# Mamba-2 layer with a mixture-of-LoRA feed-forward: the order of work within even and odd steps changed on VectorE, ScalarE and TensorE

## The chip, the cores and the metric

One core of a Trainium2 chip runs the whole program. The metric is device time in microseconds (us) of one execution. The times below are shown as the median of several runs, and the profile is one further execution with its own time. Engines are named as in the profile: PE is TensorE (PEld its weight loads), DVE is VectorE, ACT is ScalarE, POOL is GpSimd, SP is the engine that issues all DMAs here.

## The reference

Input x is 2 x 512 x 512 (two sequences, 512 tokens, width 512), float32. The part that matters is the Mamba-2 block on layer-normed x, added to x, followed by a small feed-forward (base product plus LoRA experts picked by a router):

```python
proj = hidden_states @ in_proj_w.T                  # gate 8192, hBC 8192 + 2048, dt 128
hBC = silu(causal_conv4(hBC) + conv_b)              # 4 taps per channel along time
hs, B, C = split(hBC);  dt = softplus(dt + dt_bias) # 128 heads of 64 channels, 8 groups of B and C
X = hs * dt
Y_diag = ((C @ B.T) * exp(segsum(A * dt))) @ X      # inside a chunk of 128 tokens
states = (B * decay).T @ X                          # one per chunk
new_state[c] = chunk_decay[c] * new_state[c-1] + states[c]
Y_off = C @ new_state[c-1] * exp(A_cs)              # from the chunks before
y = Y_diag + Y_off + D * hs
xg = y * silu(gate)
out = (xg * rsqrt(mean(xg^2 over a group) + eps) * norm_weight) @ out_proj_w.T
```

## The kernel before

The two sequences are worked one after the other (`b` = 0, 1). Each has a short stage for B and C (`bc_steps`) and then the long loop, `steps`, over 64 tiles of 128 channels (two heads each). All five engines run through the same list of steps, each with its own program, and meet by semaphores only (`done(engine, name, i)` waits until event `name` of tile `i` has come). There is no scheduler: within a step an engine does what its `step` function says, in the order in which it is written. At most one order is possible per engine, so an instruction that waits holds up all that stand behind it on that engine.

In step k, seven tiles are in work at different ages: `tq` = k+4 (weights), `tp` = k+3 (projection of hs), `ta` = k+2 (convolution, projection of the gate), `tx` = k+1 (x times dt, mask products), `tb` = k (state), `ty` = k-1 (y and gate), `tc` = k-2 (output product). A step is called even or odd after `tb.n`. The pieces of one step:

- PE: in odd steps `y_diag(ty, bank_b)` and `y_diag(tb, bank_d)` (L1116, both tiles of a pair); transposes of `hs` into `bank_c` (L996); `project_input` (chunk states into `bank_b`, L1107); `project_out` (L1140 to L1142); `project_state` (Y_off into `bank_b`, L1125), which waits for the carries; `project_gate(ta)` into `bank_c` and `project_hs(tp)` into `bank_a` (L987, 12 matmuls each). `project_hs` waits until the three taps of `ta` have read `bank_a`.
- DVE: in odd steps two `skip` (L817: y1 = hs x D + Y_diag, for `ty` and `tb`); y's sum (L841: y1 + y2); the gate product (L848: yg); `tap` 1 to 3 of the convolution (L759, reading `bank_a` from PSUM and `u`); `carry` 1 and 2 (L801, four small instructions, the running state over chunks); the low part of yg (L874: `y_split`); two `mix` (L823: fall x g_res into `m_t`); Y_off times its decay (L897: y2, from PSUM and `sdo`); two scans (L811: `fall`).
- ACT: `u` (L534, tap 0 out of `bank_a`), x times dt (L550, eight instructions), the copy of the first chunk's state (L571), `x_dec` (six), `wo_split` (L584), the high part of yg (L587), silu of `hs` (L597) and of the gate (L600: `sg`), the square of yg (L612), the rounding of the next weights (L528: `whi`).
- POOL: the low part of the weights (L373: `wlo`, after `whi` and after `project_hs` of the step before), the low part of the output weights (L392: `wo_split`), the sum of squares (L407: `sqacc`).

Every eighth step ends a group: PE then also sums the squares, and DVE adds `acc` to `xacc` (L696).

Of the kernel before, what the change touches and what calls it, by code (L numbers as in the profile page):

```python
# [7 lines left out]
ACT = mybir.ActivationFunctionType  # L8
# [3 lines left out]
P = 128  # L12


def preln_mamba2_moe_kernel(nc, x_d, wmain_d, wbc_d, wdt_d, par_d, bcpar_d, head_d, wo_d,
# [28 lines left out]
    with ExitStack() as ctx:  # L44
# [370 lines left out]
        def _(act):  # L415
# [43 lines left out]
            for b in range(NB):  # L459
# [76 lines left out]

                def feed_columns(t):

                    x_high(b + 1, t)
                    if b + 1 == NB and t < 2:  # L540
                        done(act, "w_lo", (b + 1) * NTILE - 1)
                        x_full(0, t)
# [11 lines left out]
                def step(tq, tp, ta, tx, tb, ty, tc):  # L554
                    if ta and ta.n >= 1:

                        done(act, "silu", ta.i - 1)
                        first_tap(ta)
                    if tx:

                        if tx.n == 0:
                            act.wait_ge(s["dt_tables"], b * 2 + 2)
                            act.wait_ge(s["dt_v"], b * 10 + 10)
                        done(act, "tr_pe", tx.i)
                        by_head(x_dt[:, tx.q], dt_tok, tx, NT).then_inc(s["x_dt_done"], 1)
                    if tb and not tx:
                        feed_columns(1)
                    if tb:

                        done(act, "state_pe", tb.i)  # L570
                        v.activation(state[:, 0, :], bank_b[:, 0:P], ACT.Copy).then_inc(s["state_first"], 1)  # L571
# [8 lines left out]
                    if ty:  # L580

                        act.wait_ge(s[f"wo_in{ty.q}"], (ty.pair + 1) * 16)
                        done(act, "out_pe", ty.i - 2)
                        v.activation(wo_split[:, ty.q, 0], woraw[:, ty.q, :], ACT.Copy).then_inc(s["wo_hi"], 1)  # L584

                        done(act, "y_gated", ty.i)
                        v.activation(y_split[:, ty.q, 0], yg[:], ACT.Copy,  # L587
                                     scale=par[:, ty.n, NORMW:NORMW + 1]).then_inc(s["y_hi"], 1)
                    if ta:
# [7 lines left out]
                        v.activation(hs[:, ta.third, :], u[:], ACT.Silu).then_inc(s["silu"], 1)  # L597

                        done(act, "gate_pe", ta.i)
                        v.activation(sg[:, ta.third, :], bank_c[:], ACT.Silu).then_inc(s["sgate"], 1)  # L600
# [4 lines left out]
                    if ty:  # L605
# [5 lines left out]
                        else:  # L611
                            v.activation(sq[:], yg[:], ACT.Square).then_inc(s["y_sq"], 1)  # L612
                    if ty and not tb and b + 1 == NB:
                        x_full(0, 2)
                        x_full(0, 3)
# [25 lines left out]
        def _(dve):  # L641
# [73 lines left out]
            for b in range(NB):  # L715
# [110 lines left out]
                def step(tq, tp, ta, tx, tb, ty, tc):  # L826
# [8 lines left out]
                    if tb and tb.n % 2:  # L835
                        skip(ty, bank_b)
                        skip(tb, bank_d)
                    if ty:
# [23 lines left out]
                    if conv:  # L862
                        tap(ta, 1)
                    if tb:
                        carry(tb, 1)
                        carry(tb, 2)
                    if tb and not ta:
                        x_low(b + 1, 0 if tx else 1)
                    if conv:
                        tap(ta, 2)  # L870
                        tap(ta, 3)
# [13 lines left out]
                    if tc and tc.g == NG - 1:  # L885
                        done(dve, "ssq_pe", tc.group)
                        v.tensor_scalar(ms[:], bank_d[:, 0:NT], 1.0 / (NG * P), EPS, ALU.mult, ALU.add)\
                            .then_inc(s["ms_done"], 1)
                    if tx and tx.n >= 2:
                        mix(tx, 0)  # L890
                        mix(tx, 1)
# [87 lines left out]
        def _(pe):  # L979
# [52 lines left out]
            for b in range(NB):  # L1032
# [121 lines left out]
                def step(tq, tp, ta, tx, tb, ty, tc):  # L1154
# [44 lines left out]
                    if ty and not tb:  # L1199
# [4 lines left out]
                        else:  # L1204
                            pe.wait_ge(s["small_in"], 32)
                            project_small(0, 0)
                    if ta and ta.n:
# [6 lines left out]
                    if tp:  # L1214
# [124 lines left out]
```

## Time and profile before

| | |
|---|---|
| median of 3 runs | 1826.11 us (1826.06 to 1827.46) |
| the profiled execution | 1827.73 us, span 1826.0 us |
| PE busy | 1671.0 us (92%) |
| DVE busy | 1592.3 us (87%) |
| ACT, POOL busy | 1089.2 us (60%), 764.0 us (42%) |
| mean granted PE clock | 0.97 of full speed |

The span is the time from the first to the last instruction of the profiled execution; the 1.7 us around it are not in the trace. A busy share near 90% on two engines at once says that they work side by side and that each still waits somewhere; where, only the rows by time tell.

### The profile page before, as it was taken

To read this page: it belongs to the slowest core of one execution; us is meant where nothing else is said; L and a number is where in the kernel's file an instruction comes from. 1 tells how busy PE (TensorE), PEld (TensorE's weight loads), DVE (VectorE), ACT (ScalarE), POOL (GpSimd) and SP (SyncE) were. 2 spreads that over 40 slices of the span, in tenths; PEclk is the share of its full clock that TensorE was granted. 3 is DMA by queue.
4 is the path that set the end of the run, shared out by engine and by line. 5 is a ranking of instruction groups with operands and counts; after the bars stand their busy time and mean duration, and the time that the engine had idled before them with its cause. 6 is when DMAs were issued, how large, how long until landed. Compare 5 with 4: busy or idle time off the path is not lost.

```text
span 1826.0 us, 29026 instructions
## 1 busy us (share of the span) xinstructions
PE 1671.0 (92%) x9728; PEld 1377.7 (75%) x9728; DVE 1592.3 (87%) x2383; ACT 1089.2 (60%) x2975; POOL 764.0 (42%) x431
## 2 busy tenths in 40 slices
PE   8999999989999999999898999999889999999989
PEld 6877777777777777777687777777777777777867
DVE  6888999889898889898777988898889889898986
ACT  6656666655665656655466656566556656566651
POOL 3434444433444444443433444444344444444420
PEclk9999999999999999999999999999999999999999
DMA  4444334443444434433135444443334344344321
GB/s 140 126 133 127 121 118 128 111 122 106 127 114 126 127 115 124 113 121 106 40 110 141 116 124 127 121 124 115 112 111 124 110 128 128 113 126 120 104 75 47
DMA packets 101556, 210.92 MB, mean 116 GB/s; under 512 B 13600, under 2 KB 30624, under 8 KB 101280
## 3 DMA queue, kind: packets, MB, share of 16 engines
q1 hardware_dynamic: 101408, 209.06, 38.9%
q8 instruction: 79, 1.29, 0.3%
q14 instruction: 69, 0.57, 0.1%
HBM read 205.87 MB, written 3.15 MB: 114 GB/s over the span
## 4 chain that ended last, share of the span: by engine, by line
PE 43%; DVE 42%; issue 13%; ACT 1%; DVEq 1%; DMA 0%; POOL 0%; SPq 0%; ACTq 0%; POOLq 0%
PE bank_c L987 13%; PE bank_a L987 12%; DVE y L841 9%; DVE u L759 9%; DVE fall L811 8%; DVE state L801 6%; PE bank_b L1125 4%; PE bank_b L1116 4%; PE bank_d L1116 3%; DVE m_t L823 3%; PE acc L987 3%; DVE y_split L874 2%; DVE xacc L696 2%; PE bank_b L987 1%; DVE yg L848 1%
## 5 line engine op out<-in xcount | busy, mean ns | idle before, releaser
L373 POOL TENSOR_TENSOR wlo<-wraw,whi 128x1024 fp32r<-128x1024 f32 x128 | 337.2, 2634 | 122.3 <-PE bank_a L987 104.7
L407 POOL TENSOR_TENSOR sqacc<-sqacc,sq 128x512 f32<-128x512 f32 x112 | 186.0, 1661 | 481.1 <-ACT sq L612 481.1
L811 DVE TENSOR_TENSOR_SCAN fall<-fade_row,ident 128x512 f32<-128x512 f32 x256 | 341.2, 1373 | 1.0 <-POOL m_t L346 1.0
L392 POOL TENSOR_TENSOR wo_split<-woraw,wo_split 128x512 fp32r<-128x512 f32 x128 | 165.1, 1290 | 333.2 <-ACT wo_split L584 333.2
L759 DVE SCALAR_TENSOR_TENSOR u<-bank_a,par,u 128x511 f32<-128x511 f32 (+2 forms) x384 | 286.0, 745 | 12.7 <-ACT u L534 8.1
L550 ACT ACTIVATE x_dt<-bank_c,dt_tok 128x64 f32<-128x64 f32 x992 | 216.6, 333 | 102.1 <-PE bank_c L996 102.1
L1125 PE MATMUL bank_b<-c_res,state 128*128 128x128 f32 x768 | 123.3, 299 | 131.0 <-DVE state L801 131.0
L600 ACT ACTIVATE sg<-bank_c 128x512 f32<-128x512 f32 x128 | 76.9, 600 | 260.0 <-PE bank_c L987 260.0
L987 PE MATMUL bank_c<-xhi,whi 128*128 128x512 f32 x512 | 230.0, 449 | 0.0
L1125 PEld LDWEIGHTS bank_b<-c_res,state 128*128 128x128 f32 x768 | 101.9, 200 | 167.5 <-DVE state L801 166.3
L987 PE MATMUL bank_c<-xhi,wlo 128*128 128x512 f32 x512 | 215.1, 420 | 0.0
L987 PE MATMUL bank_c<-xlo,whi 128*128 128x512 f32 x512 | 215.0, 420 | 0.0
L987 PE MATMUL bank_a<-xhi,whi 128*128 128x512 f32 x544 | 213.6, 393 | 0.4 <-DVE u L759 0.4
L1140 PE MATMUL acc<-wo_split,y_split 128*128 128x512 f32 x512 | 211.4, 413 | 1.7 <-DVE y_split L874 1.7
L987 PE MATMUL bank_a<-xhi,wlo 128*128 128x512 f32 x544 | 212.0, 390 | 0.0
L987 PE MATMUL bank_a<-xlo,whi 128*128 128x512 f32 x544 | 211.8, 389 | 0.0
L1142 PE MATMUL acc<-wo_split,y_split 128*128 128x512 f32 x512 | 200.5, 392 | 0.0
L1141 PE MATMUL acc<-wo_split,y_split 128*128 128x512 f32 x512 | 199.5, 390 | 0.0
L597 ACT ACTIVATE hs<-u 128x512 f32<-128x512 f32 x128 | 81.2, 634 | 165.1 <-DVE u L759 165.1
L841 DVE TENSOR_TENSOR y<-y 128x384 f32<-128x384 f32 x128 | 176.4, 1378 | 0.1
L550 ACT ACTIVATE x_dec<-bank_c,decay 128x64 f32<-128x64 f32 x744 | 174.3, 400 | 0.0
L817 DVE SCALAR_TENSOR_TENSOR y<-hs,par,bank_b 128x512 f32<-128x512 f32 x64 | 47.8, 747 | 141.0 <-PE bank_b L1116 141.0
(253 smaller groups left out, 3489.7 us busy)
## 6 DMA issues: line engine op xcount, KB each, us to landing
wraw<-in_wmain_dram SPq DMA_DIRECT2D x128, 512.0 KB, 4.3
fade_row<-fade_scratch SPq DMA_DIRECT2D x256, 256.0 KB, 4.4
woraw<-in_wo_dram SPq DMA_DIRECT2D x128, 256.0 KB, 2.7
sdo<-exp_acs_scratch SPq DMA_DIRECT2D x256, 96.0 KB, 4.3
wraw<-in_wbc_dram SPq DMA_DIRECT2D x16, 512.0 KB, 3.5
out_dram<-xacc SPq DMA_DIRECT2D x8, 256.0 KB, 2.0
xacc<-in_x_dram SPq DMA_DIRECT2D x4, 256.0 KB, 3.9
xacc<-in_x_dram SPq DMA_DIRECT2D x1, 1024.0 KB, 8.4
```

What stands on the lines that cost most here:

```text
L373: v.tensor_tensor(wlo[:, tp.q].rearrange("p a k c -> p (a k c)"), wraw[:, tp.q, :], whi[:, tp.q].rearrange("p a k c -> p (a k c)").bitcast ...
L392: v.tensor_tensor(wo_split[:, ty.q, 1], woraw[:, ty.q, :], wo_split[:, ty.q, 0].bitcast(F32), ALU.subtract).then_inc(s["wo_lo"], 1)
L407: v.tensor_tensor(sqacc[:], sqacc[:], sq[:], ALU.add).then_inc(s["sq_acc"], 1)
L550: last = v.activation(out[:, c, ch], bank[:, c * P + i * HD:c * P + (i + 1) * HD], ACT.Copy, scale=head_column(table, tile, c, i))
L759: v.scalar_tensor_tensor(out=u[:, lag:T], in0=bank_a[:, 0:T - lag], scalar=hp[:, TAP3 - lag:TAP3 - lag + 1], in1=u[:, lag:T], op0=ALU.mult ...
L811: v.tensor_tensor_scan(fall[:, i], fade_row[:, ta.q, i], ident4[:], 0.0, ALU.mult, ALU.add)\
L841: v.tensor_tensor(y1[:, ty.q, P:T], y1[:, ty.q, P:T], y2[:], ALU.add).then_inc(s["y_sum"], 1)
L987: last = v.matmul(out, a(k), c(k), start=start and k == 0 and j == 0, stop=stop and k == KC - 1 and j == 2)
L1125: last = v.matmul(bank_b[:, c * P:(c + 1) * P], state[:, c - 1, :], c_res[:, tb.g, c * P:(c + 1) * P], start=True, stop=True)
L1140: v.matmul(acc[t][:], yhi[:, tok], wohi, start=tc.g == 0, stop=False)
L1141: v.matmul(acc[t][:], yhi[:, tok], wolo, start=False, stop=False)
L1142: last = v.matmul(acc[t][:], ylo[:, tok], wohi, start=False, stop=tc.g == NG - 1)
```

## The change

The order of work inside a step is changed on three engines; no instruction is added or dropped, and no wait is taken away. On DVE, the taps and the carries come ahead of y's sum and the gate product, in an odd step as tap 1, 2, 3 and carries, in an even step as tap 1, carries, tap 2, 3; the two `mix` come ahead of the low part of yg. On ACT, in even steps, the copy of the first state comes ahead of x times dt; in all steps `hs` comes ahead of the high part of yg, and the silu of the gate comes behind the square. On PE, in even steps, `project_hs(tp)` comes ahead of `project_gate(ta)`.

```diff
@@ ACT, step
+                    if tb and tb.n % 2 == 0:
+                        first_state(tb)
                     if tx:
...
                         by_head(x_dt[:, tx.q], dt_tok, tx, NT).then_inc(s["x_dt_done"], 1)
...
-                    if tb:
-
-                        done(act, "state_pe", tb.i)
-                        v.activation(state[:, 0, :], bank_b[:, 0:P], ACT.Copy).then_inc(s["state_first"], 1)
+                    if tb and tb.n % 2:
+                        first_state(tb)
...
-                        done(act, "y_gated", ty.i)
-                        v.activation(y_split[:, ty.q, 0], yg[:], ACT.Copy,
-                                     scale=par[:, ty.n, NORMW:NORMW + 1]).then_inc(s["y_hi"], 1)
                     if ta:
...
                         v.activation(hs[:, ta.third, :], u[:], ACT.Silu).then_inc(s["silu"], 1)
-
-                        done(act, "gate_pe", ta.i)
-                        v.activation(sg[:, ta.third, :], bank_c[:], ACT.Silu).then_inc(s["sgate"], 1)
+                    if ty:
+
+                        done(act, "y_gated", ty.i)
+                        v.activation(y_split[:, ty.q, 0], yg[:], ACT.Copy,
+                                     scale=par[:, ty.n, NORMW:NORMW + 1]).then_inc(s["y_hi"], 1)
...
                             v.activation(sq[:], yg[:], ACT.Square).then_inc(s["y_sq"], 1)
+                    if ta:
+
+                        done(act, "gate_pe", ta.i)
+                        v.activation(sg[:, ta.third, :], bank_c[:], ACT.Silu).then_inc(s["sgate"], 1)
@@ DVE, step
                         skip(tb, bank_d)
+                    if conv:
+                        tap(ta, 1)
+                        if tb and tb.n % 2:
+                            tap(ta, 2)
+                            tap(ta, 3)
+                    if tb:
+                        carry(tb, 1)
+                        carry(tb, 2)
+                    if conv and not (tb and tb.n % 2):
+                        tap(ta, 2)
+                        tap(ta, 3)
...
                     if ty:
                         done(dve, "y_off", ty.i)
...
-                    if conv:
-                        tap(ta, 1)
-                    if tb:
-                        carry(tb, 1)
-                        carry(tb, 2)
...
-                    if conv:
-                        tap(ta, 2)
-                        tap(ta, 3)
...
+                    if tx and tx.n >= 2:
+                        mix(tx, 0)
+                        mix(tx, 1)
                     if ty:
                         done(dve, "y_hi", ty.i)
...
-                    if tx and tx.n >= 2:
-                        mix(tx, 0)
-                        mix(tx, 1)
@@ PE, step
+                    if tp and tb and tb.n % 2 == 0:
+
+                        done(pe, "conv", tp.i - 1, 3)
+                        project_hs(tp)
                     if ta and ta.n:
...
                         project_gate(ta)
-                    if tp:
+                    if tp and not (tb and tb.n % 2 == 0):
...
                         project_hs(tp)
```

The order of DVE in an even step in the middle of the loop, before (names: `y<-y` is y's sum, `yg` the gate product, `u` a tap, `state` the carries, `y_split` the low part of yg, `m_t` the mix, `y<-bank_b,sdo` is y2, `fall` the scans):

```order
L841 TENSOR_TENSOR y<-y 128x384
L848 TENSOR_TENSOR yg<-y,sg 128x512
L759 SCALAR_TENSOR_TENSOR u<-bank_a,par,u 128x511
L801 SCALAR_TENSOR_TENSOR state<-state,chunk_decay,bank_b 128x64 x4
L759 SCALAR_TENSOR_TENSOR u<-bank_a,par,u 128x510
L759 SCALAR_TENSOR_TENSOR u<-bank_a,par,u 128x509
L874 SCALAR_TENSOR_TENSOR y_split<-yg,par,y_split 128x512
L823 TENSOR_TENSOR m_t<-fall,g_res 128x512 x2
L897 TENSOR_TENSOR y<-bank_b,sdo 128x384
L811 SCALAR_TENSOR_TENSOR fall<-fade_row,ident 128x512 x2
```

The same step of DVE now (the line numbers are those of the changed kernel):

```order
L766 SCALAR_TENSOR_TENSOR u<-bank_a,par,u 128x511
L808 SCALAR_TENSOR_TENSOR state<-state,chunk_decay,bank_b 128x64 x4
L766 SCALAR_TENSOR_TENSOR u<-bank_a,par,u 128x510
L766 SCALAR_TENSOR_TENSOR u<-bank_a,par,u 128x509
L861 TENSOR_TENSOR y<-y 128x384
L868 TENSOR_TENSOR yg<-y,sg 128x512
L830 TENSOR_TENSOR m_t<-fall,g_res 128x512 x2
L891 SCALAR_TENSOR_TENSOR y_split<-yg,par,y_split 128x512
L907 TENSOR_TENSOR y<-bank_b,sdo 128x384
L818 SCALAR_TENSOR_TENSOR fall<-fade_row,ident 128x512 x2
```

The sum and the gate product moved behind the taps and the carries, and the low part of yg moved behind the mix. The odd step that follows on DVE now begins with the two skips and all three taps:

```order
L824 SCALAR_TENSOR_TENSOR y<-hs,par,bank_b 128x512
L824 SCALAR_TENSOR_TENSOR y<-hs,par,bank_d 128x512
L766 SCALAR_TENSOR_TENSOR u<-bank_a,par,u 128x511
L766 SCALAR_TENSOR_TENSOR u<-bank_a,par,u 128x510
L766 SCALAR_TENSOR_TENSOR u<-bank_a,par,u 128x509
L808 SCALAR_TENSOR_TENSOR state<-state,chunk_decay,bank_b 128x64 x4
L861 TENSOR_TENSOR y<-y 128x384
L868 TENSOR_TENSOR yg<-y,sg 128x512
L830 TENSOR_TENSOR m_t<-fall,g_res 128x512 x2
L891 SCALAR_TENSOR_TENSOR y_split<-yg,par,y_split 128x512
L907 TENSOR_TENSOR y<-bank_b,sdo 128x384
L818 SCALAR_TENSOR_TENSOR fall<-fade_row,ident 128x512 x2
```

Before, the sum and the gate product stood right behind the skips there too, and the carries between tap 1 and tap 2. On ACT an even step read, before (`state` is the copy of the first state):

```order
L534 ACTIVATE u<-bank_a,par 128x512
L550 ACTIVATE x_dt<-bank_c,dt_tok 128x64 x8
L571 ACTIVATE state<-bank_b 128x128
L550 ACTIVATE x_dec<-bank_c,decay 128x64 x6
L584 ACTIVATE wo_split<-woraw 128x512
L587 ACTIVATE y_split<-yg,par 128x512
L597 ACTIVATE hs<-u 128x512
L600 ACTIVATE sg<-bank_c 128x512
L612 ACTIVATE sq<-yg 128x512
L528 ACTIVATE whi<-wraw 128x1024
```

And now:

```order
L534 ACTIVATE u<-bank_a,par 128x512
L540 ACTIVATE state<-bank_b 128x128
L555 ACTIVATE x_dt<-bank_c,dt_tok 128x64 x8
L555 ACTIVATE x_dec<-bank_c,decay 128x64 x6
L589 ACTIVATE wo_split<-woraw 128x512
L598 ACTIVATE hs<-u 128x512
L602 ACTIVATE y_split<-yg,par 128x512
L615 ACTIVATE sq<-yg 128x512
L619 ACTIVATE sg<-bank_c 128x512
L528 ACTIVATE whi<-wraw 128x1024
```

The state's copy moved up past eight instructions, `hs` past the high part of yg, and `sg` down past it and the square, so that `sg` stands right ahead of `whi`.

## Rows read from the trace of the kernel before

**Rows 1.** The page: busy time of each engine, share of the span, instructions

```profile
PE 1671.0 (92%) x9728; PEld 1377.7 (75%) x9728; DVE 1592.3 (87%) x2383; ACT 1089.2 (60%) x2975; POOL 764.0 (42%) x431
```

**Rows 2.** Waits of the whole span: us in total, times, longest

```profile
DVE y L817 <- PE bank_b L1116: 141.0, 62, 4.6
PE bank_b L1125 <- DVE state L801: 131.0, 72, 3.6
```

**Rows 3.** Windows, two pairs of steps, then the two loops: length, busy, PEclk, DMA

```profile
634.12:658.56 24.44, 22.37 (x142) 18.47 (x140) 22.58 (x33) 15.43 (x44) 11.47 (x7) 1.00 0.42 124
658.56:684.58 26.02, 23.98 (x142) 19.61 (x140) 22.57 (x33) 15.40 (x44) 11.18 (x7) 0.93 0.39 127
102.17:882.77 780.60, 711.97 (x4236) 588.50 (x4234) 702.16 (x1039) 475.26 (x1361) 339.65 (x185) 0.97 0.40 118
986.50:1767.98 781.48, 713.50 (x4236) 589.24 (x4234) 701.74 (x1042) 474.55 (x1361) 337.46 (x184) 0.97 0.41 118
```

**Rows 4.** Timeline of DVE, one pair of steps: start us, us, what

```profile
634.12 0.75 DVE L817 SCALAR_TENSOR_TENSOR y<-hs,par,bank_b 128x512 f32<-128x512 f32 x1 [1.53 <-PE bank_b L1116]
...
635.65 0.74 DVE L841 TENSOR_TENSOR y<-y 128x384 f32<-128x384 f32 x1
...
640.03 1.12 DVE L874 SCALAR_TENSOR_TENSOR y_split<-yg,par,y_split 128x512 fp32r<-128x512 f32 x1
...
642.75 3.38 DVE L811 TENSOR_TENSOR_SCAN fall<-fade_row,ident 128x512 f32<-128x512 f32 x2
646.05 2.69 DVE L841 TENSOR_TENSOR y<-y 128x384 f32<-128x384 f32 x1
...
649.38 0.74 DVE L759 SCALAR_TENSOR_TENSOR u<-bank_a,par,u 128x511 f32<-128x511 f32 x1
650.04 0.97 DVE L801 SCALAR_TENSOR_TENSOR state<-state,chunk_decay,bank_b 128x64 f32<-128x64 f32 x4
650.93 1.52 DVE L759 SCALAR_TENSOR_TENSOR u<-bank_a,par,u 128x510 f32<-128x510 f32 x2
652.37 0.74 DVE L874 SCALAR_TENSOR_TENSOR y_split<-yg,par,y_split 128x512 fp32r<-128x512 f32 x1
...
654.70 2.33 DVE L811 TENSOR_TENSOR_SCAN fall<-fade_row,ident 128x512 f32<-128x512 f32 x2
```

**Rows 5.** Timeline of POOL, the same pair

```profile
639.30 1.30 POOL L392 TENSOR_TENSOR wo_split<-woraw,wo_split 128x512 fp32r<-128x512 f32 x1 [3.32 <-ACT wo_split L584]
643.66 1.38 POOL L407 TENSOR_TENSOR sqacc<-sqacc,sq 128x512 f32<-128x512 f32 x1 [3.06 <-ACT sq L612]
645.24 3.08 POOL L373 TENSOR_TENSOR wlo<-wraw,whi 128x1024 fp32r<-128x1024 f32 x1 [0.20 <-PE bank_a L987]
649.67 1.27 POOL L392 TENSOR_TENSOR wo_split<-woraw,wo_split 128x512 fp32r<-128x512 f32 x1 [1.35 <-ACT wo_split L584]
```

**Rows 6.** Timeline of PE, end of the pair, and of ACT

```profile
651.07 0.94 PE L1125 MATMUL bank_b<-c_res,state 128*128 128x128 f32 x6 [2.07 <-DVE state L801]
...
657.41 1.09 PE L1116 MATMUL bank_b<-m_t,x_dt 128*64 128x128 f32 x16
...
654.79 0.60 ACT L600 ACTIVATE sg<-bank_c 128x512 f32<-128x512 f32 x1 [1.61 <-PE bank_c L987]
```

**Rows 7.** DVE by line, whole span: count, ns min/median/max

```profile
L841 DVE TENSOR_TENSOR y<-y x128: 525/765/2700, 103.7 to 1774.9; 128x384 f32<-128x384 f32 x128
L759 DVE SCALAR_TENSOR_TENSOR u<-bank_a,par,u x384: 726/745/750, 76.7 to 1752.0; 128x511 f32<-128x511 f32 x64, 128x509 f32<-128x509 f32 x64, 128x510 f32<-128x510 f32 x64
```

**Rows 8.** Timeline of PE where its clock falls, and one pair without a fall

```profile
675.50 0.94 PE L1125 MATMUL bank_b<-c_res,state 128*128 128x128 f32 x6 [2.04 <-DVE state L801]
676.19 0.47 PE L987 MATMUL bank_c<-xhi,whi 128*128 128x512 f32 x1
...
677.09 0.63 PE L987 MATMUL bank_c<-xhi,whi 128*128 128x512 f32 x1
...
525.35 0.94 PE L1125 MATMUL bank_b<-c_res,state 128*128 128x128 f32 x6 [1.51 <-DVE state L801]
```

More of the change, by code:

```diff
@@ L535, in first_tap, with first_state @@
                                  bias=hp[:, BIAS:BIAS + 1]).then_inc(s["u0"], 1)
+                def first_state(tb):
+                    done(act, "state_pe", tb.i)
+                    v.activation(state[:, 0, :], bank_b[:, 0:P], ACT.Copy).then_inc(s["state_first"], 1)
                 def feed_columns(t):
@@ L837, in step @@
                         skip(tb, bank_d)
+                    if conv:
[9 more added lines that the diff above has]
+                        tap(ta, 3)
+                    if tb and not ta:
+                        x_low(b + 1, 0 if tx else 1)
                     if ty:
@@ L861, in step @@
                         norm_scale(b + 1)
-                    if conv:
-                        tap(ta, 1)
-                    if tb:
-                        carry(tb, 1)
-                        carry(tb, 2)
-                    if tb and not ta:
-                        x_low(b + 1, 0 if tx else 1)
-                    if conv:
-                        tap(ta, 2)
-                        tap(ta, 3)
+                    if tc and tc.g == NG - 1:
+                        done(dve, "ssq_pe", tc.group)
+                        v.tensor_scalar(ms[:], bank_d[:, 0:NT], 1.0 / (NG * P), EPS, ALU.mult, ALU.add)\
+                            .then_inc(s["ms_done"], 1)
+                    if tx and tx.n >= 2:
+                        mix(tx, 0)
+                        mix(tx, 1)
                     if ty:
@@ L884, in step @@
                             .then_inc(s["f_wlo"], 1)
[L885 to L888, printed above, removed]
-                    if tx and tx.n >= 2:
-                        mix(tx, 0)
-                        mix(tx, 1)
                     if tb:
```

## The prediction

> **What bounds the kernel now.** I read the page first: PE is busy 92% and DVE 87% of the span [rows 1], so neither is simply the bound. The waits say where they miss each other: PE waits 131.0 us for DVE's carries, and DVE waits 141.0 us, 62 times, for `y_diag` [rows 2]. 62 is the number of whole pairs of steps in the two loops, so the unit is a pair, not a step. In the windows a quiet pair takes 24.44 us and one in which PE's clock falls takes 26.02 [rows 3]. The timelines of one quiet pair show the alternation:
>
> - From `skip` (634.12) to the end of the even step's carries (650.04 + 0.97 = 651.01) DVE never idles, and PE, done with its output product, waits 2.07 us for those carries [rows 4, 6]. This front part is 651.07 - 634.12 = 16.95 us and DVE sets it.
> - From there (651.07) to the next `skip` (658.56, the end of the window) PE sets the time: state, gate, hs, `y_diag`, 7.49 us, while DVE ends its scans and then idles, 1.53 us in this pair as in the one before [rows 3, 4, 6].
>
> Without its wait PE needs 24.44 - 2.07 = 22.37 us a pair, which is also its busy time in that window [rows 3]. DVE needs 24.44 - 1.53 = 22.91.
>
> But DVE's 22.91 holds stalls inside instructions. Taps always take 0.726 to 0.750 us, y's sum 0.525 to 2.700 [rows 7]. In this pair the even step's sum starts at 646.05, while POOL's `wlo` is said to run from 645.24 to 648.32, and it ends at 648.74, 0.42 us behind it [rows 4, 5]. So they exclude each other: 2.69 - 0.53 = 2.16 us lost. The odd step's scans take 3.38 us with `sqacc` among them and 2.33 without: 1.05 lost. The odd low part of yg takes 1.12 us against 0.74, at the end of `wo_split`: 0.38; the odd sum 0.74 against 0.53, at the end of a `wlo`: 0.21 [rows 4, 5, 7]. Sum 3.80. DVE's own work is thus 22.91 - 3.80 = 19.1 us a pair. An instruction with two SBUF inputs (sum, yg, mix, low part, scan) can lose; taps, carries, skips and y2, which read PSUM, lose nothing in these rows.
>
> **The change part by part.** Nothing is added or dropped, so every term is a moved wait or a moved stall.
>
> *y's sum and yg behind the carries.* In the even step, 646.05 to 649.38 = 3.33 us stood ahead of tap 1 and of the carries for which PE waits; they go into the part in which DVE idled 1.53. In the odd step the swap changes nothing for the carries by itself: two taps come ahead in place of sum and yg (some 1.5 us for 1.4 [rows 4]). The front part is then free work of 16.95 - 3.33 - 0.21 - 0.38 - 1.05 = 12.0 us plus new stalls, and PE alone would need 22.37 - 7.49 = 14.88 there. The back part keeps the rest, 19.1 - 12.0 = 7.1 us with sum and yg in it, against PE's 7.49 [rows 4, 6]. Both parts fit under PE only while stalls stay below 22.4 - 19.1 = 3.3 us a pair. Above that the pair takes 19.1 plus the stalls, since the idle time is used up.
>
> *Stalls in the new order.* Each step of DVE is now first a stretch that no POOL work can stall (skips, taps, carries), then one in which nearly everything can be stalled (sum, yg, mix, low part, scans). A stall costs what POOL's instruction takes once the ports are its own, less some 0.1 us of start-up (the stalled sum ended 0.42 behind `wlo`, where 0.53 is its shortest): 1.27 - 0.12 = 1.15 for `wo_split`, the same for `sqacc` of equal size, and 648.32 - 646.05 - 0.12 = 2.15 for `wlo` [rows 4, 5, 7]. From below, a collision costs nothing when it falls under y2 or a tap. Counting from `skip` of an odd step as 0:
>  - `wlo` of the odd step runs at 0 to 3, under skips and taps: 0 instead of 0.21.
>  - `wo_split`, odd: POOL starts at 639.30 - 634.12 = 5.2, where sum hands to yg (3 taps to 3.8, carries to 4.7, sum to 5.2): 1.15.
>  - `sqacc`, odd: its input comes about 1.6 after yg, at 7.5 to 8.6, among mix, low part and y2: 0.7 to 1.15, I take 0.9.
>  - `wlo`, even: free to start when PE's hs ends, 645.24 - 634.12 = 11.1. The second scan is due at 12.0 + 1.15 + 0.9 - 1.7 - 1.2 = 11.2 (end of the front part less tap 1 and carries less the scan). This is a toss: `wlo` first costs 2.15, the scan first costs 0.
>  - `wo_split`, even: ready at 649.67 - 634.12 = 15.6, running to 16.9 [rows 5]. If the front part was short, sum and yg stand at 15 to 16.5 and 1.15 is lost; if it was long, nothing.
>  - `sqacc`, even: 0.7 to 1.15, I take 0.9.
>
> Case M (`wlo` misses the scan): 19.1 + 1.15 + 0.9 + 1.15 + 0.9 = 23.2 us. Case H (it hits): 19.1 + 1.15 + 0.9 + 2.15 + 0.9 = 24.2.
>
> *hs ahead of the gate in even steps.* `project_hs` waits for tap 3. The next matmul of PE starts 0.69 us after the state product's start (675.50 to 676.19) [rows 8], the two taps end 1.52 after 650.93 [rows 4], so at 652.45, where PE would be ready at 651.76: if PE is waiting for the carries, hs waits 0.7 us more, where the gate would have started at once. In case M PE arrives later than the carries and this is 0. In case H it adds about 0.3 where DVE's stalls don't already cover it: 24.5. hs also needs `wlo`, which in both cases ends by about 14.2 against hs at 15.6: 0. ACT gets `bank_a` for `u` one projection earlier than before, but DVE's tap 1 of the odd step stands behind two skips and waited for `u` in neither order: 0. `sg` and `whi` come after the later end of the gate, and the next transposes wait for `sg`: gate's end to those transposes is two `y_diag` of 1.09 us each, against 0.60 and a hand-over for `sg`: 0, with over 1 us in hand [rows 6].
>
> *ACT's moves.* Tap 1 and the carries may now start before x times dt is through. With the copy in its old place the carries would wait for it; moved up it is ready with tap 1. The cost is one short copy ahead of x_dec, which only the gate, now last on PE, waits for: 0. *SP.* No DMA is moved in its queue; `fade_row` and `sdo` are issued a step before their use: 0.
>
> *PE's clock.* Both loops show 0.97 granted [rows 3], so about 0.03 x (780.6 + 781.5) = 47 us are lost, 1.6 a fall (26.02 - 24.44). The fall shown came just behind a wait of 2.04 us for the carries: matmuls go from 0.39 to 0.63 us, the 1.2 GHz level; the wait of 1.51 us had none [rows 8]. In case M such waits vanish (take 40 us back), in case H PE waits about 1.5 and then 0.5 us, which may or may not count (take 0 to 20).
>
> *The sum.* I expect both cases to alternate, since the pairs that end a group shift the phase: mean pair (23.2 + 24.5) / 2 = 23.85, less by 0.6; 62 x 0.6 = 37. The clock gives 30. Against the profiled execution's own 1827.7 this is 1761; it stands 1.6 above the median of the runs, so 1759.
>
> One rule speaks against the change. The row shows a sum held back to the end of `wlo` [rows 4, 5]. The Trainium skill, "SBUF — State Buffer", section "Who interferes with whom", says that a VectorE instruction with two SBUF inputs contends with a GpSimd instruction that reads SBUF and that the loser of the shared ports fully blocks; the trace agrees. By that rule every POOL instruction that arrives in the new second stretch costs its whole length, which is the rival below.
>
> **The rivals.**
> - *M throughout*: the scan always wins. 62 x 1.25 = 78 us and 40 of the clock: 1709, or 1695 if a `wo_split` or two also miss. For it: 11.1 against 11.2 is close, and a late `wlo` falls under tap 1. Against: nothing in the rows sets the order.
> - *H throughout* (the change gives nothing): one wait for the carries is traded for the stalled scan and the wait for tap 3. 24.5 a pair as before, 0 to 20 us of clock: 1806 to 1826.
> - *Slower: bunched stalls.* All five POOL instructions that can meet the second stretch cost in full: 19.1 + 4 x 1.15 + 2.15 = 25.9, that is 62 x 1.4 = +87, or 1913 against the median. It decides from 5.3 us of stalls a pair on. Against: before, of six only four cost something, 3.8 in all.
> - *The gate's end*: if `sg`, behind the square on ACT, came over 1 us later, transposes would wait. A term that only adds to the cases.
>
> **How the numbers follow.** A difference under 0.2% (3.7 us) can't be told from none here. Alternation 0.46, M throughout 0.24, H throughout 0.17 (a quarter of it within 0.2%), bunched stalls 0.11, all else 0.02. The range goes from 1695 (M) to 1822 (H with little of the clock) and leaves out the slower case. Faster 0.83, same 0.05, slower 0.12.
>
> **What would show it.** DVE's wait for `y_diag` falls from 141 us to under 30; PE's for the carries from 131 to under 70, with a new one for the taps ahead of `bank_a` matmuls. y's sum no longer reaches 2.7 us often; scans and mix with over 2 and over 1.5 us come in its place. PEclk rises above 0.97. Pairs come in two lengths. It is wrong if DVE still idles over 1 us a pair, or if stalls total over 5.3 us.

## The result and the profile after

The changed kernel takes 1738.23 us, the median of 4 runs (1736.59 to 1740.52), against 1826.09 for the kernel before (4 runs): a ratio of 0.9522 (95% interval 0.9505 to 0.9538), 4.8% faster. The prediction was 1759 with a range from 1695 to 1822, so the direction and the range held and the gain was 88 us instead of 67. Two of its terms, put at nothing, were wrong all the same, as the experiments show: TensorE's swap and ScalarE's moves.

The page of the changed kernel, the line that answers to [rows 1]:

```profile
PE 1651.8 (95%) x9728; PEld 1357.6 (78%) x9728; DVE 1628.9 (94%) x2383; ACT 1085.5 (63%) x2975; POOL 777.3 (45%) x431
```

DVE is busy 37 us longer than before for the same instructions: more of its time is spent inside stalled ones. Over the 62 pairs the stalls grew from 3.2 to 3.8 us a pair on the mean. The waits of the whole span, which answer to [rows 2] (us in total, times, longest):

```profile
PE bank_b L1135 <- DVE state L808: 25.3, 25, 2.7
DVE y L824 <- PE bank_b L1126: 16.1, 10, 3.3
PE bank_a L997 <- DVE u L766: 11.8, 25, 0.5
```

PE waits 25 us for the carries instead of 131, DVE 16 us for `y_diag` instead of 141, and the new wait for a tap ahead of hs is there 25 times, at most 0.5 us. The windows, which answer to [rows 3]: a quiet pair, a long one, one that ends a group, and the first loop.

```profile
643.60:666.47 22.87, 22.59 (x139) 18.57 (x137) 22.63 (x33) 15.27 (x45) 11.47 (x7) 1.00 0.52 133
410.15:435.24 25.09, 22.85 (x140) 18.55 (x138) 24.84 (x35) 15.49 (x45) 10.64 (x6) 1.00 0.39 121
666.47:690.50 24.03, 23.03 (x138) 19.04 (x138) 23.78 (x39) 14.83 (x44) 11.16 (x6) 1.00 0.50 126
98.70:829.60 730.90, 700.79 (x4234) 577.33 (x4232) 717.08 (x1038) 474.72 (x1363) 348.27 (x185) 0.99 0.44 126
```

The first loop fell from 780.6 to 730.9 us, and its granted clock rose from 0.97 to 0.99; over the whole span the mean went from 0.970 to 0.988. The timeline of DVE in the quiet pair answers to [rows 4]:

```profile
643.61 0.72 DVE L824 SCALAR_TENSOR_TENSOR y<-hs,par,bank_b 128x512 f32<-128x512 f32 x1
644.25 0.74 DVE L824 SCALAR_TENSOR_TENSOR y<-hs,par,bank_d 128x512 f32<-128x512 f32 x1
644.91 2.31 DVE L766 SCALAR_TENSOR_TENSOR u<-bank_a,par,u 128x511 f32<-128x511 f32 x3
...
648.02 1.64 DVE L861 TENSOR_TENSOR y<-y 128x384 f32<-128x384 f32 x1
...
652.64 2.97 DVE L818 TENSOR_TENSOR_SCAN fall<-fade_row,ident 128x512 f32<-128x512 f32 x2
655.53 0.72 DVE L766 SCALAR_TENSOR_TENSOR u<-bank_a,par,u 128x511 f32<-128x511 f32 x1
656.18 0.97 DVE L808 SCALAR_TENSOR_TENSOR state<-state,chunk_decay,bank_b 128x64 f32<-128x64 f32 x4
...
658.50 0.55 DVE L861 TENSOR_TENSOR y<-y 128x384 f32<-128x384 f32 x1
...
659.70 3.49 DVE L830 TENSOR_TENSOR m_t<-fall,g_res 128x512 f32<-128x512 f32 x2
...
664.24 2.33 DVE L818 TENSOR_TENSOR_SCAN fall<-fade_row,ident 128x512 f32<-128x512 f32 x2
666.49 0.72 DVE L824 SCALAR_TENSOR_TENSOR y<-hs,par,bank_b 128x512 f32<-128x512 f32 x1
```

There is no idle time left on DVE. The stalls are 1.1 us in the odd sum (1.64 against 0.53), 0.6 in the odd scans (2.97 against 2.33) and 2.2 in the even mix (3.49 against 1.29 in the odd step), 3.9 in all. That is no less than the 3.8 of the quiet pair before, but in this pair PE never waits for the carries; its only wait is one of 0.3 us for a skip. POOL in the same pair, with `wo_split` and `sqacc` at the two stalled mixes, answers to [rows 5]:

```profile
647.98 1.27 POOL L392 TENSOR_TENSOR wo_split<-woraw,wo_split 128x512 fp32r<-128x512 f32 x1 [2.12 <-ACT wo_split L589]
651.75 1.66 POOL L407 TENSOR_TENSOR sqacc<-sqacc,sq 128x512 f32<-128x512 f32 x1 [2.50 <-ACT sq L615]
654.68 3.14 POOL L373 TENSOR_TENSOR wlo<-wraw,whi 128x1024 fp32r<-128x1024 f32 x1 [1.26 <-PE bank_a L997]
659.47 1.47 POOL L392 TENSOR_TENSOR wo_split<-woraw,wo_split 128x512 fp32r<-128x512 f32 x1 [1.66 <-ACT wo_split L589]
661.13 1.50 POOL L407 TENSOR_TENSOR sqacc<-sqacc,sq 128x512 f32<-128x512 f32 x1 [0.19 <-ACT sq L615]
```

`wlo` asks at 654.68, when the second scan already runs (it began at 655.61 - 1.2 = 654.4), and so waits itself and then works under tap and carries: case M of the prediction. In a long pair it comes first. DVE there (the last row is an instruction of the layer norm), then POOL, and PE's two waits behind it:

```profile
418.44 1.78 DVE L891 SCALAR_TENSOR_TENSOR y_split<-yg,par,y_split 128x512 fp32r<-128x512 f32 x1
...
420.61 4.48 DVE L818 TENSOR_TENSOR_SCAN fall<-fade_row,ident 128x512 f32<-128x512 f32 x2
...
429.17 0.54 DVE L685 TENSOR_SCALAR xn_upper<-xacc,mean,rstd 128x512 f32<-128x512 f32 x1
```

```profile
421.22 2.79 POOL L373 TENSOR_TENSOR wlo<-wraw,whi 128x1024 fp32r<-128x1024 f32 x1 [1.54 <-PE bank_a L997]
```

```profile
426.67 0.94 PE L1135 MATMUL bank_b<-c_res,state 128*128 128x128 f32 x6 [1.70 <-DVE state L808]
428.12 0.50 PE L997 MATMUL bank_a<-xhi,whi 128*128 128x512 f32 x1 [0.51 <-DVE u L766]
```

The scans take 4.48 us instead of 2.33, PE waits 1.70 for the carries and 0.51 for tap 3, and the pair takes 25.09: case H. Ten of 62 pairs are of this kind, with 25.1 to 27.0 us. Each of them also holds other work on DVE: eight stand at tiles 20 to 28, where the layer norm is worked, and two at tiles 30 to 34 of the second sequence, where other work on `xacc` is done. No pair without such work is of case H. The pairs that only end a group take 24.0 us, and in them the scan starts 0.1 us ahead of `wlo`.

### The profile page after: what moved, and what is told of

Read it like the earlier page. It is cut to its first block, busy times and chain, and to the rows that moved or that the text cites. A ratio compares the mean times of both kernels' runs of the same rounds, so it can differ in the third digit from the quotient of the medians.

```text
span 1734.9 us, 29026 instructions
## 1 busy us (share of the span) xinstructions
PE 1651.8 (95%) x9728; PEld 1357.6 (78%) x9728; DVE 1628.9 (94%) x2383; ACT 1085.5 (63%) x2975; POOL 777.3 (45%) x431
## 3 DMA queue, kind: packets, MB, share of 16 engines
q8 instruction: 79, 1.29, 0.3%
## 4 chain that ended last, share of the span: by engine, by line
DVE 52%; PE 29%; issue 17%; ACT 1%; DVEq 0%; DMA 0%; POOL 0%; SPq 0%; ACTq 0%; POOLq 0%
DVE fall L818 11%; DVE u L766 9%; PE bank_a L997 8%; PE bank_c L997 6%; DVE y L861 5%; DVE yg L868 5%; DVE state L808 5%; DVE m_t L830 5%; DVE y L824 4%; PE acc L997 3%; DVE y_split L891 3%; DVE y L907 3%; DVE xacc L703 2%; PE bank_b L1126 2%; PE bank_d L1126 1%
## 5 line engine op out<-in xcount | busy, mean ns | idle before, releaser
L373 POOL TENSOR_TENSOR wlo<-wraw,whi 128x1024 fp32r<-128x1024 f32 x128 | 351.1, 2743 | 366.5 <-ACT whi L528 233.9
L818 DVE TENSOR_TENSOR_SCAN fall<-fade_row,ident 128x512 f32<-128x512 f32 x256 | 357.0, 1433 | 1.0 <-POOL m_t L346 1.0
L407 POOL TENSOR_TENSOR sqacc<-sqacc,sq 128x512 f32<-128x512 f32 x112 | 176.6, 1576 | 182.5 <-ACT sq L615 182.5
L830 DVE TENSOR_TENSOR m_t<-fall,g_res 128x512 f32<-128x512 f32 x248 | 242.8, 1019 | 0.0
L997 PE MATMUL bank_a<-xhi,whi 128*128 128x512 f32 x544 | 223.6, 411 | 11.8 <-DVE u L766 11.8
L997 PE MATMUL bank_c<-xhi,whi 128*128 128x512 f32 x512 | 206.4, 403 | 0.0
L997 PE MATMUL bank_c<-xhi,wlo 128*128 128x512 f32 x512 | 200.4, 391 | 0.0
L997 PE MATMUL bank_c<-xlo,whi 128*128 128x512 f32 x512 | 200.0, 391 | 0.0
L602 ACT ACTIVATE y_split<-yg,par 128x512 fp32r<-128x512 f32 x128 | 92.8, 725 | 146.4 <-DVE yg L868 146.4
L534 ACT ACTIVATE u<-bank_a,par 128x512 f32<-128x512 f32 x128 | 99.1, 775 | 78.4 <-PE bank_a L997 78.4
```

Of the source, the lines that this page charges most:

```text
L373: v.tensor_tensor(wlo[:, tp.q].rearrange("p a k c -> p (a k c)"), wraw[:, tp.q, :], whi[:, tp.q].rearrange("p a k c -> p (a k c)").bitcast ...
L407: v.tensor_tensor(sqacc[:], sqacc[:], sq[:], ALU.add).then_inc(s["sq_acc"], 1)
L818: v.tensor_tensor_scan(fall[:, i], fade_row[:, ta.q, i], ident4[:], 0.0, ALU.mult, ALU.add)\
L830: v.tensor_tensor(m_t[:, ta.q, i], chunks(fall[:, i]), g_res[:, ta.g], ALU.mult)\
L997: last = v.matmul(out, a(k), c(k), start=start and k == 0 and j == 0, stop=stop and k == KC - 1 and j == 2)
```

## The experiments

All ratios are to the kernel before on the same chip.

### VectorE's order alone

ScalarE's and TensorE's programs are those of before, VectorE's that of the change (in outline, not the code itself):

```diff
 @block.scalar   as before
-@block.vector   as before
+@block.vector   as changed
 @block.tensor   as before
```

> VectorE takes the new order, ScalarE and TensorE keep the old one. Theory A (the gain comes from VectorE's order, the copy of the first state ahead of x times dt is needed to cash it in): the even step's carries now wait for the copy, which stands behind eight instructions of ScalarE; some 0.9 us a pair of the gain of 1.5 is lost, 1770 to 1795 us, with a wait of the carries L801 for ScalarE's copy. Theory B (VectorE's order alone is the gain): 1735 to 1745. Theory C (the gain comes from TensorE's swap and ScalarE): 1815 or more.

Measured: 1776.91 us, ratio 0.9731 (0.9717 to 0.9746). The copy is waited for as theory A said:

```profile
DVE state L801 <- ACT state L571: 53.9, 54, 1.1
```

VectorE's order by itself gives 49 of the 88 us. `wlo` of the odd step is here queued behind `sqacc` and asks 1.0 us ahead of `skip`, when the second scan (615.01 to 617.24) already runs, so it waits and does not hold that scan back:

```profile
613.99 2.17 POOL L407 TENSOR_TENSOR sqacc<-sqacc,sq 128x512 f32<-128x512 f32 x1 [3.50 <-ACT sq L612]
616.12 3.29 POOL L373 TENSOR_TENSOR wlo<-wraw,whi 128x1024 fp32r<-128x1024 f32 x1
```

### ScalarE and TensorE alone

VectorE's program is that of before, the other two are those of the change (in outline again):

```diff
-@block.scalar   as before
+@block.scalar   as changed
 @block.vector   as before
-@block.tensor   as before
+@block.tensor   as changed
```

> ScalarE and TensorE take the new order, VectorE keeps the old one. Theory A: the even step's carries still stand behind y's sum, and hs ahead of the gate then waits for tap 3 as well, 0.7 us a pair on the path: 1826 + 62 x 0.7 = 1870 us. Theory C (TensorE's swap is a gain by itself): below 1820. If hs's wait falls under something else: 1826.

Measured: 2089.89 us, ratio 1.1449 (1.1432 to 1.1466). The sign is that of theory A, the size is not: 264 us and not 44. PE waits much longer for the carries, and a wait is there that I had not thought of: the low part of yg follows the taps on VectorE, and the high part now stands behind silu of hs on ScalarE, which itself waits for those taps.

```profile
PE bank_b L1132 <- DVE state L808: 234.7, 110, 5.1
DVE y_split L881 <- ACT y_split L602: 170.9, 127, 2.0
```

### TensorE's swap alone

The kernel before with hs ahead of the gate in even steps, nothing else.

```diff
+                    if tp and tb and tb.n % 2 == 0:
+                        done(pe, "conv", tp.i - 1, 3)
+                        project_hs(tp)
                     if ta and ta.n:
...
                         project_gate(ta)
-                    if tp:
+                    if tp and not (tb and tb.n % 2 == 0):
```

> The kernel before with TensorE's swap alone (hs ahead of the gate in even steps). Theory: hs waits 0.7 us a pair for tap 3, which stands behind the carries, and more where the clock falls behind the longer wait: 1850 to 1900 us, a wait of bank_a's matmuls for a tap in all even steps. Rival (as in the changed order, the swap moves wlo of the odd step away from DVE's work and gains): below 1826. If the 2090 us of ScalarE and TensorE together come from the swap: above 2000; if they come from ScalarE's order, which puts the high part of yg behind hs and so behind the taps, this kernel stays below 1900.

Measured: 1958.4 us, ratio 1.0714 (1.0698 to 1.073), 130 us slower. That is above the range of the theory, and it lies between the two bounds that were to part the swap from ScalarE's order: the swap alone makes half of the 264 us. The wait for a tap explains only a part of it:

```profile
PE bank_b L1125 <- DVE state L801: 200.8, 120, 3.7
PE bank_a L987 <- DVE u L759: 27.7, 57, 0.5
```

In even steps the gate is now last on PE, so ScalarE's silu of the gate, the square and the rounding of the next weights come later, and with them GpSimd's `sqacc` and then `wlo`: in the odd step `wlo` starts 1.4 us behind the start of `skip` (597.17 against 595.79) instead of 0.5 ahead of it (633.62 against 634.12 in the kernel before). It meets the sum, which in the old order stands right behind the skips and ahead of the odd step's carries. DVE, then POOL:

```profile
595.79 0.75 DVE L817 SCALAR_TENSOR_TENSOR y<-hs,par,bank_b 128x512 f32<-128x512 f32 x1 [2.31 <-PE bank_b L1116]
...
597.32 2.66 DVE L841 TENSOR_TENSOR y<-y 128x384 f32<-128x384 f32 x1
```

```profile
597.17 2.39 POOL L373 TENSOR_TENSOR wlo<-wraw,whi 128x1024 fp32r<-128x1024 f32 x1
```

### The changed kernel with the gate first

TensorE's program is that of before, the other two as changed.

```diff
-                    if tp and tb and tb.n % 2 == 0:
-                        done(pe, "conv", tp.i - 1, 3)
-                        project_hs(tp)
                     if ta and ta.n:
...
-                    if tp and not (tb and tb.n % 2 == 0):
+                    if tp:
```

> The changed kernel with TensorE's old order (gate ahead of hs in even steps too). Theory A (the swap gives nothing by itself; the gate fills the 0.5 us in which hs waits for tap 3 in long and group pairs): 1725 to 1745 us, no wait of bank_a matmuls for a tap in even steps. Theory B (with the old order the weights are rounded 1 us earlier, so wlo of the odd step starts under the even step's second scan, and u comes later than tap 1 needs it): 1750 to 1790, scans over 2 us at the end of even steps.

Measured: 1880.1 us, ratio 1.0302 (1.0284 to 1.032): slower than before, and outside what either theory gave, with theory B's mechanism. The weights are rounded before hs ends, `wlo` starts as soon as hs has ended, and now falls between the scans at the end of the even step (DVE, then POOL):

```profile
619.42 4.44 DVE L818 TENSOR_TENSOR_SCAN fall<-fade_row,ident 128x512 f32<-128x512 f32 x2
623.78 0.72 DVE L824 SCALAR_TENSOR_TENSOR y<-hs,par,bank_b 128x512 f32<-128x512 f32 x1
```

```profile
619.93 2.85 POOL L373 TENSOR_TENSOR wlo<-wraw,whi 128x1024 fp32r<-128x1024 f32 x1 [2.11 <-PE bank_a L997]
```

The skip comes late, and `project_input` waits for it, 139.1 us in all where the changed kernel has 10.9:

```profile
PE bank_b L1117 <- DVE y L824: 139.1, 60, 2.9
```

With the other moves in place the swap is worth 1880 - 1738 = 142 us. But beside VectorE's order alone (1777 us) this kernel has only ScalarE's moves more, and they cost 1880 - 1777 = 103 us. With them the square stands ahead of the silu of the gate, so `sqacc` is done early (it starts 5.8 us ahead of `skip` instead of 3.2, medians), and `wlo` starts 3.9 us ahead of `skip` instead of 1.0. So the swap takes back what ScalarE's moves would cost with the gate first, and 39 us more.

### The gate first, and wlo held back behind the scans

If moving `wlo` out from between the scans is all that the swap does, holding `wlo` back must give the same. POOL waits, in every step, until both scans of the step before are done.

```diff
                         done(pool, "hs_pe", tp.i - 1)
+                        if tx and ty:
+                            done(pool, "fall_done", tx.i, 2)
                         split_weights(tp)
```

> The changed kernel with TensorE's old order (gate first, 1880 us by itself) and GpSimd's wlo held back in every step until both scans of the step before are done. Theory (the 142 us between gate first and hs first are the second scan held back by a wlo that comes 1 us earlier in odd steps): no scan over 2.5 us, a pair at 23 us, the whole 1710 to 1745 us. Rival (the old TensorE order costs by itself, through u or the transposes that come later): 1800 or more, with scans of 1.2 us and the waits elsewhere.

Measured: 1713.62 us, ratio 0.9377 (0.9362 to 0.9393). One wait takes the gate-first kernel from 1880 to 1714. The longest scan falls from 3.35 to 2.23 us; the line of the scans, gate first, and then with `wlo` held back:

```profile
L818 DVE TENSOR_TENSOR_SCAN fall<-fade_row,ident x256: 1191/1209/3353, 79.2 to 1807.2; 128x512 f32<-128x512 f32 x128
```

```profile
L820 DVE TENSOR_TENSOR_SCAN fall<-fade_row,ident x256: 1190/1203/2231, 79.3 to 1639.7; 128x512 f32<-128x512 f32 x128
```

### The changed kernel with wlo behind the scans in even steps

```diff
                         done(pool, "hs_pe", tp.i - 1)
+                        if ty and ty.n % 2:
+                            done(pool, "fall_done", tx.i, 2) if tx else None
                         split_weights(tp)
```

> The changed kernel with one wait more: in even steps GpSimd's wlo starts only when both scans of the step before are done, so that it can't fall between them. Theory (the ten pairs of 25 to 27 us are those in which wlo holds back the second scan): no scan over 2.5 us, all quiet pairs at 22.9, the clock's falls behind waits of 1.9 us gone: 10 x 2.2 + 5 x 1.6 = 30 us less, 1705 to 1715. Rival (those pairs are long for another reason, layer-norm work in them): 1730 to 1740. If wlo, later by up to 1 us, holds hs back in even steps: slower than 1738.

Measured: 1716.28 us, ratio 0.9399 (0.9383 to 0.9415), 22 us under the changed kernel: the theory, with a somewhat smaller size, since the ten former long pairs settle at 23.8 to 24.9 us and not at 22.9. So the rival has a part too: holding `wlo` back takes 1.2 to 2.9 us off each long pair, and the layer norm or other work in it keeps the rest. No scan is over 2.23 us any more. With `wlo` held back, in every step for gate first (1713.6) and in even steps for hs first (1716.3), the two are nearly alike, so the swap has no other effect that counts there.

### The kernel before with wlo behind the gate product

No order changes; in even steps POOL starts `wlo` only when yg is done.

```diff
                         done(pool, "hs_pe", tp.i - 1)
+                        if ty and ty.n % 2:
+                            done(pool, "y_gated", ty.i)
                         split_weights(tp)
```

> The kernel before with one wait more: in even steps GpSimd's low part of the weights (wlo) starts only when VectorE's gate product is done, so that it can't hold back y's sum. No order changes on any other engine. Port theory (what the sum cost ahead of the carries was mostly the stall by wlo, 2.15 us of 3.3): y's sum takes 0.53 us in all even steps, the carries come 1.5 to 2.1 us earlier, TensorE's wait for them goes from 2.07 to under 0.6, a pair takes 22.4 to 23.0 and the whole 1680 to 1740 us. Order theory (only the place of sum and gate product counts, the stall moves to the next instruction with two SBUF inputs): 1800 to 1826. If wlo comes too late for the projection of hs: over 1826.

Measured: 1705.95 us, ratio 0.9341 (0.9326 to 0.9356). This is the fastest kernel of the study, 32 us under the change, with one wait in place of all its moves. Its even step on DVE (a quiet pair takes 22.7 us), and PE's wait for the carries in the whole span:

```profile
646.62 1.58 DVE L843 TENSOR_TENSOR y<-y 128x384 f32<-128x384 f32 x1
648.23 0.69 DVE L850 TENSOR_TENSOR yg<-y,sg 128x512 f32<-128x512 f32 x1
648.84 0.74 DVE L761 SCALAR_TENSOR_TENSOR u<-bank_a,par,u 128x511 f32<-128x511 f32 x1
649.88 0.98 DVE L803 SCALAR_TENSOR_TENSOR state<-state,chunk_decay,bank_b 128x64 f32<-128x64 f32 x4 [0.30 <-ACT state L573]
```

```profile
PE bank_b L1127 <- DVE state L803: 39.2, 57, 3.5
```

The sum takes 1.58 us where it took 2.69: not the 0.53 that I had expected, for `sqacc` now meets it. It is enough: PE's wait for the carries falls from 131.0 to 39.2 us.

### The copy, the odd step, and two attempts at more

The changed kernel with the copy of the first state behind x times dt in even steps:

```diff
-                    if tb and tb.n % 2 == 0:
-                        first_state(tb)
...
-                    if tb and tb.n % 2:
+                    if tb:
                         first_state(tb)
```

> The changed kernel with ScalarE's copy of the first state behind x times dt in even steps too. Theory A (in the run with VectorE's order alone the carries waited 53.9 us for this copy, and that was what was lost): 1765 to 1785 us, the wait back at 50 us or more. Theory B (the loss there came from the gate's side of the order): 1738 to 1750.

Measured: 1757.09 us, ratio 0.963 (0.9613 to 0.9647). The wait is back (44.9 us, 43 times), the loss is 19 us and so less than expected. DVE's stalls shrink by nearly as much as it waits, from 3.8 to 3.2 us a pair on the mean: the mix, for one, is then clear of POOL.

The changed kernel with VectorE's odd steps in the old order:

```diff
-                    if conv:
+                    odd = tb and tb.n % 2
+                    if conv and not odd:
                         tap(ta, 1)
-                        if tb and tb.n % 2:
-                            tap(ta, 2)
-                            tap(ta, 3)
...
+                    if odd:
+                        if conv:
+                            tap(ta, 1)
+                        carry(tb, 1)
+                        carry(tb, 2)
+                        if conv:
+                            tap(ta, 2)
+                            tap(ta, 3)
                     if tc and tc.g == NG - 1:
```

> The changed kernel, but in odd steps VectorE works in the old order: y's sum and gate product right behind the skips, then tap 1, carries, taps 2 and 3. Theory A (only the even step's move is the gain; in the odd step the sum meets the tail of wlo, which the changed ScalarE order has made 1 us later, 1 to 2 us lost): 1745 to 1800 us. Theory B (the odd step's move is half of the gain, since hs on ScalarE now stands ahead of the high part of yg and needs the taps early): 1800 or more. If both orders are alike there: 1738.

Measured: 1739.98 us, ratio 0.9534 (0.9516 to 0.9553), not to be told from the changed kernel. That is a balance: quiet pairs take 23.3 to 23.7 us and not 22.9 to 23.0, but five and not ten pairs take over 25. The odd step's move gives nothing on the whole; the even step's is the gain.

The fastest kernel with the copy moved up as well:

```diff
+                    if tb and tb.n % 2 == 0:
+                        done(act, "state_pe", tb.i)
+                        v.activation(state[:, 0, :], bank_b[:, 0:P], ACT.Copy).then_inc(s["state_first"], 1)
                     if tx:
...
-                    if tb:
+                    if tb and tb.n % 2:
```

> The kernel before with wlo behind the gate product in even steps (1706 us by itself) and, besides, ScalarE's copy of the first state ahead of x times dt in even steps. The trace of that run shows VectorE's carries waiting 0.3 us for this copy in quiet pairs and TensorE then not waiting at all for them. Theory A (TensorE's own 22.4 us bound the quiet pair of 22.65): 1695 to 1706, at most 0.2 us a pair. Theory B (VectorE's 0.3 us are on the path): 1680 to 1695.

Measured: 1711.14 us, ratio 0.9379 (0.9365 to 0.9393): no gain over 1705.95, rather a loss of 5. DVE's wait of 0.3 us is gone, and one of 0.7 us for the high part of yg comes in its place.

The fastest kernel with VectorE's odd steps in the changed order:

```diff
+                    odd = tb and tb.n % 2
+                    if odd:
+                        if conv:
+                            tap(ta, 1)
+                            tap(ta, 2)
+                            tap(ta, 3)
+                        carry(tb, 1)
+                        carry(tb, 2)
                     if ty:
                         done(dve, "y_off", ty.i)
...
-                    if conv:
+                    if conv and not odd:
                         tap(ta, 1)
-                    if tb:
+                    if tb and not odd:
                         carry(tb, 1)
                         carry(tb, 2)
...
-                    if conv:
+                    if conv and not odd:
                         tap(ta, 2)
                         tap(ta, 3)
```

> The kernel before with wlo behind the gate product in even steps (1706 us) and, besides, VectorE's odd steps in the changed order, taps and carries ahead of y's sum. Theory (in odd steps the sum meets the tail of wlo for 0.6 us, and carries and output product end together; with the taps first the sum is clear of it): TensorE's wait of 0.2 us for the odd carries goes, 1690 to 1706. Rival (wo_split then meets sum and gate product, and the low part of yg waits longer): 1706 to 1730.

Measured: 1769.34 us, ratio 0.968 (0.9665 to 0.9694): the rival, and by more than it gave. `wo_split` stalls the gate product, the low part of yg then waits for its high part, and PE's wait for the carries is 91 us and not 39:

```profile
618.76 1.78 DVE L858 TENSOR_TENSOR yg<-y,sg 128x512 f32<-128x512 f32 x1
621.33 0.75 DVE L884 SCALAR_TENSOR_TENSOR y_split<-yg,par,y_split 128x512 fp32r<-128x512 f32 x1 [0.79 <-ACT y_split L589]
```

## Why the prediction held, and where it did not

- **What bounds.** DVE's front part and PE's back part alternate, and the waits of 131 and 141 us are what can be had: held. They fell to 25 and 16 us. DVE has no idle time in a quiet pair, as the prediction had it.
- **The even step's move.** It takes the sum and its stall from ahead of the carries: held, and shown twice. VectorE's order alone gives 49 us; and holding `wlo` back without any move gives 120 us, so the stall by `wlo` ahead of the carries (2.16 of the 3.33 us) was the larger part of what the sum cost there.
- **Stalls in the new order.** The five terms of case M were 1.15, 0.9, 0, 1.15 and 0.9, and the rows have 1.1, 0.6, 0, 1.1 and 1.1. The pair came to 22.87 us where 23.2 was forecast. Case H came to 25.09 where 24.5 was forecast. Its four stalls come to 5.2 us (1.0 in yg, 1.0 in each low part, 2.2 in the scan) against 5.1, and two layer-norm instructions of 0.5 us stand in this pair, for which the prediction had no term. DVE never waits in it, so PE's 0.5 us for tap 3, priced at 0.3, are covered.
- **The mix of the cases.** This term was mis-sized. Half of the pairs were to be of case H; 10 of 62 are. "11.1 against 11.2" was not a toss: in a quiet pair the second scan has begun at 10.8 us behind `skip` and `wlo` asks at 11.1, since the odd step's stalls came to 1.7 and not 2.05 us and both skips now follow each other at once. Nor do the pairs that end a group tip it, as the prediction had them do: they stay in case M by 0.1 us, but fell only from 24.75 to 24.0 us. In this run only pairs with other work on DVE ahead of the scans are of case H.
- **hs ahead of the gate: 0.** This step was wrong. The prediction looked at who waits for PE's results and counted neither the later `sg` nor the later `whi` as a cost. It did not ask when `wlo` then starts, though it had said that `wlo` of the odd step runs at 0 to 3 us. With ScalarE's new order that place is owed to the swap: without it `wlo` holds back the second scan, and 142 us are lost. Under the old orders of DVE and ACT the same swap costs 130 us. Only the sum of all moves came out in the range.
- **ACT's moves: 0.** That the copy must go ahead held, for 19 us. That the rest costs nothing was wrong, for the same reason: the prediction did not ask when `sqacc` and `wlo` start once the square stands ahead of `sg`. Beside VectorE's new order and the gate first, ScalarE's moves cost 103 us; beside VectorE's old order and the swap, some 130. With VectorE's order and the swap in place, what they are worth was not measured.
- **The clock.** 30 us were forecast. The mean granted clock went from 0.970 to 0.988, so about 0.030 x 1826 = 55 us lost became 0.012 x 1735 = 21, and by this estimate 34 came back. In five of the ten long pairs it still falls, to the 1.2 GHz level, and there PE has just waited 1.77 to 1.95 us for the carries.
- **The slower rival.** Bunched stalls cost 3.9 us and not 6.7. Its point of decision (5.3 us of stalls a pair) fits the gate-first run, which has 5.4 us a pair on the mean and is slower than before. It is no clean test: DVE also idles 0.9 us a pair there and the granted clock is 0.961, and the mean pair takes 26.0 us, not 19.1 + 5.4 = 24.5.
- **The collisions.** Those shown here cost up to a whole instruction: a scan of 1.2 us takes up to 3.35 with a `wlo` ahead of it, and a `wlo` of 2.4 us that comes second takes 3.14. The rule weighed in the prediction (the Trainium skill, "SBUF — State Buffer", "Who interferes with whom": the loser of the shared ports is fully blocked) agrees with these rows. What would have saved the two wrong steps is to put the rule's question, who starts first, to TensorE's swap and ScalarE's moves as well.

What stays open: ScalarE's order of hs and the high part of yg, and its `sg` behind the square, were not taken apart, neither in the 103 us with the gate first nor in the some 130 us beyond the swap in the run with ScalarE and TensorE alone. No run has VectorE's and TensorE's moves without ScalarE's.

## What to carry to other kernels

When VectorE and GpSimd both work on SBUF, read the longest duration of each VectorE instruction beside its shortest before reading any wait: a stall inside an instruction shows as busy time, and the wait it causes is put down to another engine. Then ask of every move, on whatever engine, when GpSimd's instructions will start afterwards. Holding a GpSimd instruction back by one semaphore until VectorE is past the critical stretch can give more than an order worked out on three engines, and it takes out a race that is decided here by 0.1 to 0.3 us. It does not take out the others: with `wlo` held, VectorE's odd step in the changed order still lost 63 us, with `wo_split` in the gate product.

## What the runs showed of the hardware

- In the timelines shown here, an instruction of GpSimd that starts while VectorE's instruction with two SBUF inputs runs goes on at that instruction's end, ahead of VectorE's next one. So one `wlo` between two back-to-back scans costs the second its whole length (3.35 us for 1.2).
- The scan (up to 3.35 us for 1.2), the sum (1.64 for 0.53), the gate product (1.78 for 0.69), the mix and the low part of yg (1.78 for 0.74), with both tensor inputs in SBUF, can be stalled; taps (0.715 to 0.751 us), carries (0.249 to 0.283) and y2 (0.541 to 0.554), with one input in PSUM, never are in the changed kernel's whole span.
- The same work took from 1706 to 2090 us in thirteen kernels that differ only in order and in one wait. In two pairs of them that wait alone, on `wlo`, is worth 120 us (1826 to 1706) and 166 us (1880 to 1714).
